# Weight transposes, layer norm with QKV projection, and routing tables in one block

**Trace summary.** How to read it: one execution, slowest core, us unless ns; L and a number is a source line. 1 busy time by engine, 2 the same in 40 slices (tenths; PEclk the granted TensorE clock), 3 DMA queues, 4 the chain that set the end, 5 groups by cost and what they waited for, 6 DMA issues and landing times. The chain is left out here.

```text
span 3372.1 us, 56077 instructions
## 1 busy us (share of the span) xinstructions
PE 2753.7 (82%) x12452; PEld 2084.2 (62%) x12452; DVE 2305.3 (68%) x5107; ACT 1970.1 (58%) x6061; POOL 2084.1 (62%) x2242
## 2 busy tenths in 40 slices
PE   5671889999989999889998999999866763599998
PEld 3340666767667767667676777677634531477776
DVE  3333799999999999999999999999734541122222
ACT  1001788888888888888888888888622320122222
POOL 0001777777777777777777777777612336576666
PEclk7785899999999999999999999999956655799999
DMA  2224777777777777777777777777814211133332
GB/s 87 86 77 60 213 213 214 214 213 215 214 214 214 214 214 215 214 213 214 214 214 214 214 213 214 215 213 214 175 28 144 66 56 44 33 62 60 60 61 35
DMA packets 239721, 528.31 MB, mean 157 GB/s; under 512 B 61994, under 2 KB 120484, under 8 KB 239333
## 3 DMA queue, kind: packets, MB, share of 16 engines
q0 software_dynamic: 158528, 464.24, 50.2%
q1 hardware_dynamic: 80933, 61.08, 6.3%
HBM read 485.01 MB, written 43.82 MB: 157 GB/s over the span
## 5 line engine op out<-in xcount | busy, mean ns | idle before, releaser
L624 POOL DMA_INDIRECT a_kv_ring<-kv_table,a_meta x1664 | 1586.5, 953 | 557.2 <-issue 453.4
L772 PE MATMUL a_total<-a_kv_ring,a_onehot 128*128 128x264 f32 x3328 | 945.6, 408 | 152.4 <-DVE a_total L719 138.2
L756 PE MATMUL a_q_edge<-acc,a_onehotT 128*128 x3328 | 897.0, 393 | 34.9 <-DVE a_prod L640 19.7
L772 PEld LDWEIGHTS a_total<-a_kv_ring,a_onehot 128*128 128x128 f32 x3328 | 577.2, 193 | 278.5 <-DVE a_kv_ring L707 163.3
L756 PEld LDWEIGHTS a_q_edge<-acc,a_onehotT 128*128 128x128 f32 x3328 | 588.5, 191 | 234.2 <-issue 169.7
L640 DVE TENSOR_TENSOR a_prod<-a_q_edge,a_kv_ring 128x512 f32<-128x512 f32 x832 | 567.9, 683 | 169.7 <-DVE a_att L649 94.8
L707 DVE TENSOR_TENSOR a_kv_ring<-a_p,a_kv_ring 128x512 f32<-128x512 f32 x832 | 563.6, 678 | 21.6 <-ACT a_p L884 21.3
L843 ACT ACTIVATE a_onehot<-iota_bf,a_meta 128x128 f32<-128x128 bf16 x1664 | 576.0, 402 | 2.9 <-DMA a_meta<-meta_table 2.9
L649 DVE TENSOR_REDUCE a_att<-a_prod 128x16 f32<-128x512 f32 x832 | 558.5, 671 | 0.4
L862 ACT COPY acc<-a_total 128x264 f32 x832 | 315.5, 379 | 379.2 <-PE a_total L772 340.6
L853 ACT ACTIVATE a_onehot<-a_onehot,ones 128x256 f32<-128x256 f32 x832 | 434.2, 522 | 0.1
(11 more groups left out here) (247 smaller groups left out, 2411.5 us busy)
## 6 DMA issues: line engine op xcount, KB each, us to landing
a_kv_ring<-kv_table,a_meta POOLq DMA_INDIRECT x1664, 3.8
kv_table<-p_kv SPq DMA_DIRECT2D x49, 256.0 KB, 2.0
w<-in_W SPq DMA_DIRECT2D x2, 4096.0 KB
a_begins<-begins_table SPq DMA_DIRECT2D x104, 64.5 KB
p_x_t<-in_x SPq DMA_DIRECT2D x7, 896.0 KB, 5.2
n_x<-in_x SPq DMA_DIRECT2D x7, 896.0 KB, 5.2
z_table<-n_ln SPq DMA_DIRECT2D x49, 128.0 KB, 1.7
out<-acc SPq DMA_DIRECT2D x7, 896.0 KB, 4.1
```

The lines of the kernel that those rows point to most:

```text
L624: pool.indirect_dma_start(kv_ring[:, 2 * slot + u, :], None, d["kv_table"], bass.IndirectOffsetOnAxis(ap=meta[:, c, 2 * n + u:2 * n + u + ...
L756: mm = pe.matmul(q_edge[(c * STEPS + s) % 3][:, u * D:(u + 1) * D], onehotT[:, s % 2, u, :], core.acc[:, bass.ds(blk * W + (W + HEADS), D) ...
L772: mm = pe.matmul(total[:, 0:W], onehot[:, slot, u, :], kv_ring[:, 2 * slot + u, D - HEADS:2 * D], start=False, stop=True, skip_group_check ...
```

**Timings so far.**

- median of three runs: 3372.83 us
- the profiled execution, its own time: 3373.94 us
- its span in the profile: 3372.1 us
- TensorE matmul busy: 2753.7 us (82%)
- VectorE busy: 2305.3 us (68%)
- ScalarE busy: 1970.1 us (58%)
- GpSimd busy: 2084.1 us (62%)

**Task.**

```python
def _L0_gnn_ref(x, edge_index, W_qkv, b_qkv, W_ff, b_ff):   # x comes in layer-normed
    senders, receivers = edge_index
    qkv = x @ W_qkv.T + b_qkv
    Q, K, V = ...                      # 8 heads of 32 each
    att = einsum('mhd,mhd->mh', Q[receivers], K[senders]) * INV_SQRT_DK
    # softmax over the edges of each receiver
    out = segment_sum(attention[:, :, None] * V[senders], receivers, num_segments=N)
    return out.reshape(N, H * DV) @ W_ff.T + b_ff

x = x + _L0_gnn_ref(_layernorm(x), [src, dst], ...)
x = x + _L0_ffn_ref(_layernorm(x)[None], ...)[0]            # 8 experts, top 2
```

**Change tried.** The functions `phase_constants`, `phase_project` and `phase_route` become one, `phase_prepare`, with one block. All 49 blocks of x are written out in straight code, without a loop. x is asked for first, by SyncE; the weights are asked for by ScalarE's queue. There are two buffers for a round of x, and the normalized rows overwrite them. TensorE transposes block n+1 ahead of projecting block n. The routing work of VectorE is cut into pieces, and a piece stands behind the bias addition of a given block; its transfers, transposes and copies stand at given blocks of the other engines. The unused `ident_bf` goes.

```diff
-def phase_constants(nc, core, d):
...
-def phase_project(nc, core, d):
...
-def phase_route(nc, core, d):
+def phase_prepare(nc, core, d):
...
+        x_t = sb("p_x_t", [P, 2, SB, D], F32)
...
+                def load_x(t):
+                    if t >= 2:
+                        sp.wait_ge(s["tp"], (t - 1) * SB)
+                    sp.dma_start(x_t[:, t % 2, :, :], d["x"][t * SB * P:(t + 1) * SB * P, :]
+                                 .rearrange("(j p) c -> p j c", p=P)).then_inc(x_in[t % 2], 16)
...
+                load_x(0)
...
+                load_x(1)
+                sp.wait_ge(wt_used, WT)
+                sp.dma_start(d["wff_table"], wffT[:, :, :]).then_inc(wff_out, 16)
+                for n in range(BLOCKS):
+                    sp.wait_ge(s["qkv"], n + 1)
+                    sp.dma_start(d["kv_table"][n * P:(n + 1) * P, :], kv[:, n % SB, :]).then_inc(kv_out[n % SB], 16)
+                    if n % SB == SB - 1 and n // SB + 2 < ST:
+                        load_x(n // SB + 2)
+                    if n == 33:
+                        tables()
+                    if n == 38:
+                        tables_back()
+                    if n == 44:
+                        row_table()
...
+                moments(0, range(SB))
+                aggregate(0)
+                invert(0)
+                normalize(0, range(SB))
+                count_tiles()
+                for n in range(BLOCKS):
+                    t, j = n // SB, n % SB
+                    if t + 1 < ST:
+                        if j < 3:
+                            moments(t + 1, ((0, 1, 2), (3, 4), (5, 6))[j])
+                        if j == 2:
+                            aggregate(t + 1)
+                        if j == 3:
+                            invert(t + 1)
+                        if j >= 3:
+                            normalize(t + 1, ((0, 1), (2, 3), (4, 5), (6,))[j - 3])
+                    biased(n)
+                    if n == 0:
+                        group_sizes()
+                    if n == 1:
+                        visit_starts()
...
+                    if n == 16:
+                        read_rows()
+                    if 17 <= n < 24:
+                        locals_of((2 * (n - 17), 2 * (n - 17) + 1))
...
+                    if n == 42:
+                        same_blocks()
+                        entering()
+                    if n == 43:
+                        row_tables()
...
+                def project(n):
+                    pe.wait_ge(s["xhT"], n + 1)
+                    if n >= 2:
+                        pe.wait_ge(s["qkv"], n - 1)
+                    for lo, hi in ((0, 512), (512, 768)):
+                        for k in range(KC):
+                            mm = pe.matmul(qp[n % 2][:, lo:hi], xhT[:, n % 3, k, :], wqkvT[:, k, lo:hi],
+                                           start=(k == 0), stop=(k == KC - 1))
+                    mm.then_inc(s["qkvp"], 1)
...
+                for n in range(BLOCKS):
+                    if n + 1 < BLOCKS:
+                        turn(n + 1)
+                    project(n)
+                    if n == 0:
+                        pe.wait_ge(step, 1)
+                        pe.matmul(sums_ps[:, 0:NB1], core.ones[:, :], cnt[:, :], start=True, stop=True
+                                  ).then_inc(cnt_ps, 1)
+                    if 18 <= n < 18 + VC:
+                        turn_meta(n - 18)
+                    if 43 <= n < 45:
+                        keep_row(n - 43)
```

More of the change, by code:

```diff
@@ L181, in phase_project @@
-def phase_project(nc, core, d):
[L183 to L266, removed]
-                    for j in range(SB):
-                        n = t * SB + j
-                        pe.wait_ge(s["xh"], n + 1)
-                        need(pe, s["xhT"], n if j == 0 else n - 1)
-                        for k in range(KC):
-                            mm = pe.transpose(tp[j % 2][:, k, 0:P], xh[:, j, k * P:(k + 1) * P], core.ident[:, :])
-                        mm.then_inc(s["tp"], 1)
-                    for j in range(SB):
-                        n = t * SB + j
-                        pe.wait_ge(s["xhT"], n + 1)
-                        need(pe, s["qkv"], n if j == 0 else (n - 1 if j == 1 else n - 2))
-                        for lo, hi in ((0, 512), (512, 768)):
-                            for k in range(KC):
-                                mm = pe.matmul(qp[j % 3][:, lo:hi], xhT[:, j, k, :], core.wqkvT[:, k, lo:hi],
-                                               start=(k == 0), stop=(k == KC - 1))
-                        mm.then_inc(s["qkvp"], 1)
-                rounds(pe, lambda t: None, second)
@@ L390, in _ @@
                 sp.wait_ge(begins_out, 48)
                 sp.wait_ge(ends_in, 48)
-            @block.tensor
[L394 to L400, removed]
-                    pe.transpose(tp[c % 2][:, 0, :], src_f[:, c, :], core.ident[:, :])
-                    pe.transpose(tp[c % 2][:, 1, :], loc_f[:, c, :], core.ident[:, :]).then_inc(tp_done, 1)
-                pe.wait_ge(same_ready, 1)
-                for h in range(2):
-                    pe.matmul(keep_ps[h][:, 0:HALF], core.ones[0:1, :], same[:, h * HALF:(h + 1) * HALF],
-                              start=True, stop=True).then_inc(keep_done, 1)
@@ L408, in _ @@
[L408 to L419 removed]
+                sp.wait_ge(wff_out, 16)
@@ L421, in _ @@
+                for j in range(SB):
+                    sp.wait_ge(kv_out[j], 16 * ST)
             @block.vector
@@ L430, in then @@
                     dve.wait_ge(chain, done[0])
-                dve.wait_ge(iotas, 2)
-                dve.wait_ge(first_in, 32)
-                dve.tensor_copy(bound[:, :], bound_i[:, :])
-                dve.tensor_copy(visit[:, :], visit_i[:, :])
-                dve.memset(one[:, :], 1.0)
-                then(dve.tensor_copy(firstf[:, :], first[:, :]))
-                then(dve.tensor_tensor(below[:, :, :], firstf[:, :].unsqueeze(1).to_broadcast([P, NB1, full + 1]),
-                                       bound[:, :].unsqueeze(2).to_broadcast([P, NB1, full + 1]), ALU.is_lt))
@@ L464, in _, with moments, aggregate @@
-                for n, out in enumerate((vb, vt, vend)):
+                def moments(t, js):
+                    for j in js:
+                        dve.wait_ge(x_in[t % 2], 16 * (t // 2 + 1))
+                        if t >= 2:
+                            dve.wait_ge(s["mv"], (t - 1) * SB)
+                        dve.bn_stats(stats[:, t % 2, j, :], x_t[:, t % 2, j, :]).then_inc(s["stats"], 1)
+                def aggregate(t):
+                    for j in range(SB):
+                        dve.wait_ge(s["stats"], t * SB + j + 1)
+                        if t >= 2:
+                            dve.wait_ge(s["std"], t - 1)
+                        dve.bn_aggr(mv[:, t % 2, j, :], stats[:, t % 2, j, :]).then_inc(s["mv"], 1)
@@ new lines, in invert, with normalize @@
+                def invert(t):
+                    dve.wait_ge(s["std"], t + 1)
+                    dve.reciprocal(rstd[:, t % 2, :], std[:, t % 2, :]).then_inc(s["rstd"], 1)
+                def normalize(t, js):
+                    for j in js:
+                        dve.wait_ge(s["rstd"], t + 1)
+                        row = x_t[:, t % 2, j, :]
+                        dve.tensor_scalar(row, row, mv[:, t % 2, j, 0:1], rstd[:, t % 2, j:j + 1], ALU.subtract,
+                                          ALU.mult).then_inc(s["xh"], 1)
@@ new lines, in biased @@
+                def biased(n):
+                    dve.wait_ge(s["qkvp"], n + 1)
+                    if n >= SB:
+                        dve.wait_ge(kv_out[n % SB], 16 * (n // SB))
+                    if n == 0:
+                        dve.wait_ge(b_in, 16)
+                    dve.tensor_tensor(core.acc[:, (n + 1) * W + HEADS:(n + 2) * W], qp[n % 2][:, 0:D],
+                                      b_qkv[:, 0:D], ALU.add)
+                    dve.tensor_tensor(kv[:, n % SB, :], qp[n % 2][:, D:3 * D], b_qkv[:, D:3 * D],
+                                      ALU.add).then_inc(s["qkv"], 1)
@@ new lines, in count_tiles @@
+                def count_tiles():
+                    dve.wait_ge(iotas, 2)
+                    dve.wait_ge(first_in, 32)
+                    dve.tensor_copy(bound[:, :], bound_i[:, :])
+                    dve.tensor_copy(visit[:, :], visit_i[:, :])
+                    dve.memset(one[:, :], 1.0)
+                    then(dve.tensor_copy(firstf[:, :], first[:, :]))
+                    then(dve.tensor_tensor(below[:, :, :], firstf[:, :].unsqueeze(1).to_broadcast([P, NB1, full + 1]),
+                                           bound[:, :].unsqueeze(2).to_broadcast([P, NB1, full + 1]), ALU.is_lt))
+                    dve.tensor_reduce(cnt[:, :], below[:, :, :], X, ALU.add).then_inc(step, 1)
@@ new lines, in group_sizes @@
+                def group_sizes():
+                    dve.wait_ge(cnt_ps, 1)
```

(164 more changed lines are left out.)

227 lines of the change are left out of this document (107 added, 120 removed).

**Effect.** The kernel now needs 3.5% less time.

The changed kernel takes 3253.62 us (median of four runs, 3251.82 to 3256.32), the kernel before 3373.32 us beside it: 119.7 us less, a ratio of 0.9645 with a 95% interval of 0.9633 to 0.9657. The profiled execution has a span of 3252.4 us.

The account below looks back on a forecast made before the run. TensorE's work was taken as the floor of the new block; 20 + 152 + 20 + 15 + 5 = 212 us to the first gather, 123 us sooner, gave 3250 us, with 8 chances in 10 for 3222 to 3276 us.

Parts of the forecast that it names:

- The path: Ahead of the attention: no engine is kept full over 313 us, so an earlier first gather comes straight off the time.
- TensorE as the floor: In the new block: TensorE's work sets the pace, some 3.1 us a block, 152 us for 49 blocks.
- The waits at the borders of rounds: In the block loop: x asked for late costs TensorE 4 us at each of five borders, about 20 us.
- The sum: From kernel start to the attention's first gather: 20 + 152 + 20 + 15 + 5 = 212 us, 123 us sooner.
- The rest: Routing pieces, 28 small transposes and small transfers cost 15 us; last store and change to the attention 5 us.
- The start: At the kernel's beginning: the first transpose of x comes at 20 us.
- The way to the other side: In the attention: TensorE granted a lower clock; 5% on 2753.7 busy us costs 138 us, time about 3388 us.

**Why the prediction was right.**

The main cause of the measured gain: the work ahead of the attention was two stretches, one behind the other, a projection of 224.8 us and a routing of 87.9 us, and became one of 190.8 us, while the 3037 us behind it stayed what they were (3036.6 and 3038.8 us). The attention's first gather went from 335.4 to 213.65 us, 121.7 us sooner; the time fell by 119.7 us, from 3373.3 to 3253.6 us. With the routing alone put back behind the projection, 48.6 us of that gain were lost; with the layer norm of a round alone put back in one piece, 26.3 us.

Point by point:

- **The path.** I held that an earlier first gather comes straight off the time. It does: 121.7 us there, 119.7 us in the end.
- **TensorE as the floor.** I held that TensorE's work sets the pace, and took 3.1 us a block, 152 us in all, from 20 us of the kernel before. I read the 14 transposes in them as those of 3.5 blocks; a block has two (98 for 49 blocks), so they are those of 7 blocks, and the same 20 us give 3.0 us a block. The stretch also held 0.9 us of waits. In the changed kernel, projections without a wait start 2.80 us apart, which makes 137 us for 49 blocks: my 152 us were 15 us too many. That TensorE is the floor is shown by asking for x two blocks sooner: then the stretch is 148.8 us, 145.6 of them busy on TensorE, and VectorE, which I gave 2 us of a block's 3 and the routing the rest, is busy for 112 us of it.
- **The waits at the borders of rounds.** I counted 4 us at each of five borders, 20 us. Four were 5.9, 3.1, 2.2 and 2.8 us, 14 us together, and for the reason I gave: x is asked for only when the bias of a round's last block is done, and VectorE wants it next. (That request is for the round after the next, not for the next as I wrote.) Their size was partly luck: I set 10 us for load, three moments and bias, where the prices I had, 5.2, 1.3 and 1.1 us, give 7.6; from the last bias of a round to the first of the next VectorE took 9.3, 7.8, 7.4 and 7.5 us. The fifth wait was 21.4 us and is the step I missed: the load then asked for stood among the routing tables' small pieces and took 19.8 us. With those tables sent two blocks later, behind the load, TensorE's wait there was 3.1 us.
- **The sum.** All of TensorE's waits for the bias came to 36.3 us, 16 us more than my 20, and cancelled the 15 us that I had too many for the floor. Two terms were off by as much the one way as the other; that the sum fits so well (212 us forecast, 213.65 us measured for the first gather) is luck.
- **That these waits came from the place of the request** is shown twice. With a third buffer for x, each load asked for seven blocks sooner, the kernel took 3215.1 us; with two buffers and the request two blocks sooner, 3212.9 us. Each removes all but 1 to 2 us of TensorE's 36.3 us of waits.
- **The rest.** For routing pieces, small transposes and transfers I had 15 us and for the end 5; what is left of the measured time is 23 us (213.65 - 17.2 - 137 - 36.3). Three projections behind a border wait, at 4.5 to 5.5 us in place of 2.8, make some 6 us of it; I had no term for them.
- **The start.** First transpose at 20 us forecast, 17.2 us measured. It owes nothing to asking for x first: with x asked for only behind the weights it came at 16.4 us and the first gather at 213.2 us; the time was 3257.9 us beside a before of 3375.4 us, no different within the interval. Loaded together, weights and x delay each other: the weights landed at 9.5 us and not at 6.8, and x took 7.3 us from its request and not 5.8.
- **The way to the other side** was a lower clock in the attention. It did not come: 0.92 granted there before and after.

Which part of the change brought what, by putting each back (of 119.7 us; the runs' intervals leave some 5 us either way):

| put back | gain lost |
|---|---|
| routing behind the projection | 48.6 us |
| layer norm of a round in one piece | 26.3 us |
| seven transposes ahead of the projections | none |
| all three | 75.1 us |
| these, and the square root ahead of ScalarE's copies | 96.1 us |

The last line had no place in my prediction. The kernel before lost part of its time because ScalarE, in its order, took the square root for the next round, and so waited for that round's variances, before it copied this round's transposes; with two buffers of transposes filled, TensorE then stood some 10 us at every border (64.1 us in all before, 54.2 us with the root put back, 5.3 us with the root behind the copies, where waits of 27.3 us for the bias remain). The change moved that square root behind the copies in passing. What is left, 23.6 us, is a start 5.4 us earlier, the load of the first edges' receivers, some 5 us that are now hidden, a first border at which x is already there (5.4 us), slightly shorter waits at the other borders (4.5 us), and some 3 us that I did not take apart. No run separates the loops and ends of stages that went, or the accumulators for projected blocks, of which the kernel before had three and the changed one has two.

**What to carry to other kernels.**

In a pipeline of engines that each work in order, look for the instruction that waits for the next round and stands ahead of work of this one: here the square root ahead of the copies, and the load asked for behind the last store. Moving the request for that load two blocks forward was worth 43.9 us, over a third as much as the whole rewrite; a third buffer, tried in its place, brought no more (40.6 us). Look also at what a large load meets on its way: here four tables of small pieces held up the one large load asked for behind them, from the same queue and from another alike.

**What the runs showed of the hardware.**

- Four tables of small pieces kept the DMA engines busy from 304.7 to 321.2 us in the kernel before, at 34 GB/s. In the changed kernel a load of 896 KB, which lands 5.2 us after its issue in the kernel before, takes 19.8 us among them, and 21.2 us when they come from another queue.
- Behind a wait of 5.9 us TensorE was granted 0.50, the lower of its two levels (1.2 GHz), for the next 5.4 us, and then the full clock again. The rows of the changed kernel show the stretch, its length, busy us and instructions of PE, PEld, DVE, ACT and POOL, the granted clock, the DMA share, and GB/s:

```profile
52.80:58.20 5.40, 5.40 (x9) 2.87 (x10) 2.55 (x13) 0.30 (x1) 3.99 (x4) 0.50 0.65 194
58.20:63.80 5.60, 5.60 (x22) 3.38 (x21) 3.57 (x9) 0.74 (x2) 1.99 (x2) 0.99 0.50 156
```

A block projected in the first of these took 5.46 us, at the full clock 2.8 us, so that this wait cost 2.7 us beyond its 5.9. It was not so behind every wait: behind those of 2.2 and 2.8 us the block took 2.82 us. Where the request for x came sooner, the granted clock was 1.00 over the stretch.
